# Key broadcasts by head, block exponentials in six groups, and new instruction orders in a fused two-layer cross-attention

## The diff under test

The key rows are laid out by head, scale and shift of one head next to each other, and two transfers of one row each (16 x 128 elements, to 64 partitions) replace the two transfers that each held both heads. GpSimd's multiplication and addition wait for both of them, and the slot's next broadcasts wait for the addition that last read it. In groups 3, 6, 9, 12, 14 and 15 the branch of `softmax0` that was there unused is taken: VectorE makes the negated maximum only, and ScalarE reads the scores from PSUM in eight blocks of 64 columns, with the maximum as its bias. The lists of calls of all engines and of the transfers, and the PSUM banks in them, are new.

```diff
-EXP_BY_BLOCKS = []
+EXP_BY_BLOCKS = [3, 6, 9, 12, 14, 15]
...
-        k_spread = sb("k_spread", [2 * C, SPREAD_SLOTS, 2, PAIRS * P])
-        s_spread = sb("s_spread", [2 * C, SPREAD_SLOTS, 2, PAIRS * P])
+        k_spread = sb("k_spread", [2 * C, SPREAD_SLOTS, 2, 2, PAIRS * P])
...
+        def key_rows(b, which):
+
+            by_half = rows[:, b, 8:40].rearrange("p (h z g a) -> p z g a h", h=2, z=2, a=PAIRS)
+            return by_half[:, which, 0:len(BATCHES[b]), :, :]
...
                 if at >= SPREAD_SLOTS:
-                    sp.wait_ge(ks_done, BATCHES[b - SPREAD_SLOTS][-1] + 1 - len(TURNED))
-                sp.dma_start(k_spread[:, at % SPREAD_SLOTS, :, :].rearrange("p g t -> p (g t)"),
-                             rows_dram[at, 8:24, :].rearrange("(h r) t -> h (r t)", h=2).unsqueeze(1
-                             ).broadcast_to([2, C, 8 * P])).then_inc(k_spread_in[at % SPREAD_SLOTS], 16)
-
-            def spread_s(b):
...
                     sp.wait_ge(cfT_shifted, BATCHES[b - SPREAD_SLOTS][-1] + 1 - len(TURNED))
-                sp.dma_start(s_spread[:, at % SPREAD_SLOTS, :, :].rearrange("p g t -> p (g t)"),
-                             rows_dram[at, 24:40, :].rearrange("(h r) t -> h (r t)", h=2).unsqueeze(1
-                             ).broadcast_to([2, C, 8 * P])).then_inc(s_spread_in[at % SPREAD_SLOTS], 16)
+                for h in range(2):
+                    sp.dma_start(k_spread[HALF[h], at % SPREAD_SLOTS, :, :, :].rearrange("p z g t -> p (z g t)"),
+                                 rows_dram[at, 8 + 16 * h:24 + 16 * h, :].rearrange("r t -> (r t)").unsqueeze(0
+                                 ).broadcast_to([C, 16 * P])).then_inc(k_spread_in[at % SPREAD_SLOTS], 16)
...
-                spread_in(pool, k_spread_in, g)
+                spread_in(pool, k_spread_in, g, 32)
...
-                                   blocks(k_spread[:, slot, half, :]), ALU.mult).then_inc(ks_done, 1)
+                                   blocks(k_spread[:, slot, 0, half, :]), ALU.mult).then_inc(ks_done, 1)
...
-                spread_in(pool, s_spread_in, g)
+                spread_in(pool, k_spread_in, g, 32)
...
-                                   blocks(s_spread[:, slot, half, :]), ALU.add).then_inc(cfT_shifted, 1)
+                                   blocks(k_spread[:, slot, 1, half, :]), ALU.add).then_inc(cfT_shifted, 1)
...
             scale_xt(4)
+            scale_xt(5)
             scale_kt(4)
-            scale_cf(5)
-            scale_xt(5)
+            shift_kt(4)
```

More of the change, by code:

```diff
@@ L372, in _ @@
             load_x(0)
+            load_x(1)
             load_wk()
-            load_x(1)
+            load_w128()
+            load_cf(1)
+            load_cf(2)
+            load_x(2)
+            load_x(3)
             load_wv()
-            load_x(2)
-            load_cf(1)
-            load_w128()
+            load_xt(0)
             load_wt()
-            load_xt(0)
-            load_x(3)
-            load_cf(2)
+            load_x(4)
             load_cf(3)
-            load_x(4)
+            load_x(5)
@@ L385, in _ @@
             load_cf(4)
+            load_ct(0)
             load_cf(5)
-            load_ct(0)
-            load_x(5)
             load_xt(1)
+            load_ct(1)
+            load_kt(4)
+            load_xt(2)
+            load_x(6)
+            load_kt(5)
+            load_x(7)
+            load_xt(3)
             load_cf(6)
[L391 to L394, removed]
+            load_x(8)
+            load_xt(4)
+            load_kt(6)
             load_cf(7)
-            load_x(7)
@@ L412, in _ @@
-            spread_s(3)
+            load_x(11)
+            load_x(12)
             store_rows(4)
-            load_xt(7)
+            load_xt(8)
+            spread_x(4)
             load_ct(4)
[L416 to L422, removed]
             load_cf(9)
             load_x(13)
-            spread_s(4)
+            load_kt(7)
+            spread_k(4)
+            load_kt(8)
@@ L426, in _ @@
+            store_rows(5)
+            load_xt(9)
             load_ct(5)
-            load_kt(8)
-            load_ct(6)
+            spread_k(5)
+            load_x(14)
+            spread_x(5)
             load_xt(10)
-            store(0)
             load_cf(10)
-            store_rows(5)
-            load_cf(11)
             load_xt(11)
             load_kt(9)
-            spread_x(5)
-            spread_k(5)
-            load_kt(10)
-            spread_s(5)
-            store_rows(6)
-            load_xt(12)
@@ L442, in _ @@
[L442 to L449, removed]
+            load_cf(11)
+            load_ct(6)
+            load_xt(12)
+            store(0)
+            store(1)
+            load_xt(13)
+            store_rows(6)
+            load_ct(7)
+            load_cf(12)
+            spread_x(6)
+            load_ct(8)
+            load_kt(10)
             spread_k(6)
@@ L451, in _ @@
             load_cf(13)
+            store(2)
+            load_x(15)
+            load_kt(11)
+            store(3)
             load_kt(12)
-            load_ct(8)
-            store(1)
-            store(2)
-            load_kt(13)
[L457 to L461, removed]
+            store_rows(7)
+            spread_x(7)
+            spread_k(7)
+            load_cf(14)
+            load_cf(15)
+            load_xt(14)
@@ L462, in _ @@
+            load_kt(13)
             load_ct(9)
             store(4)
-            spread_k(7)
+            load_xt(15)
             load_ct(10)
-            load_cf(15)
-            load_xt(15)
-            spread_s(7)
+            load_ct(11)
             load_kt(14)
-            load_ct(11)
+            store_rows(8)
             load_kt(15)
+            store(5)
             load_ct(12)
-            store_rows(8)
+            spread_x(8)
+            spread_k(8)
             load_ct(13)
-            spread_k(8)
@@ L476, in _ @@
[L476 to L480, removed]
             store(6)
             store(7)
+            load_ct(14)
             store(8)
@@ L619, in _ @@
             shift_kt(5)
+            scale_xt(6)
+            scale_xt(7)
+            shifts(5)
+            scale_cf(5)
+            probs0(4)
             scale_kt(6)
-            scale_xt(6)
+            shift_kt(6)
+            scale_kt(7)
             probs1(1)
-            scale_cf(6)
[L624 to L630, removed]
+            probs0(5)
+            shift_kt(7)
@@ L631, in _ @@
+            scale_kt(8)
+            probs1(2)
+            shift_kt(8)
+            scale_xt(8)
+            scale_xt(9)
+            probs1(3)
+            probs0(6)
+            probs0(7)
+            scale_cf(6)
+            shifts(6)
             scale_cf(7)
+            probs0(8)
             scale_cf(8)
-            shift_kt(7)
-            shifts(6)
+            scale_kt(9)
+            probs1(4)
+            shift_kt(9)
             scale_cf(9)
-            scale_kt(8)
-            scale_xt(8)
@@ L658, in _ @@
-            scale_cf(12)
+            probs0(9)
+            shifts(7)
+            shift_kt(10)
+            probs1(5)
+            scale_cf(11)
+            scale_cf(12)
+            probs1(6)
+            scale_kt(11)
+            shift_kt(11)
+            probs0(10)
+            scale_xt(12)
+            probs1(7)
+            scale_kt(12)
+            probs0(11)
+            shift_kt(12)
+            shifts(8)
+            probs1(8)
+            scale_xt(13)
             scale_cf(13)
-            probs1(6)
@@ L910, in _ @@
-            copy_rowsT(3, 0)
-            copy_wfc(3)
-            softmax0(2, 6)
-            copy_t0(3, 0)
-            copy_prob0T(1, 6)
+            copy_fca(7)
+            copy_prob0T(0, 6)
+            softmax0(1, 2)
+            copy_mix0(0, 6)
+            copy_wfc(2)
+            softmax0(2, 0)
+            x_logs(4)
+            copy_t0(3, 2)
+            copy_cfT(3, 3)
+            copy_prob0T(1, 7)
+            x_rstds(4)
             cf_logs(4)
+            res_logs(0)
+            res_rstds(0)
@@ new lines, in _ @@
+            gain(3, 3)
+            copy_prob0T(4, 0)
+            copy_t1(2, 6)
+            copy_t0(7, 7)
+            copy_mix0(4, 3)
+            softmax0(6, 1)
+            copy_prob1T(1, 0)
+            copy_prob0T(5, 3)
+            softmax1(2, 5)
+            copy_mix1(1, 2)
+            x_logs(7)
+            copy_t1(3, 7)
+            copy_mix0(5, 5)
+            softmax0(7, 0)
+            res_logs(4)
+            copy_prob1T(2, 7)
+            res_rstds(4)
+            softmax1(3, 0)
@@ new lines, in _ @@
+            softmax1(4, 6)
+            copy_prob1T(4, 0)
+            res_logs(6)
+            res_rstds(6)
+            copy_t1(5, 5)
+            gain(6, 6)
+            res_logs(7)
+            copy_mix1(4, 4)
+            res_rstds(7)
+            softmax0(9, 2)
+            copy_prob0T(8, 0)
+            gain(7, 4)
+            copy_mix0(8, 6)
+            copy_t1(6, 1)
+            copy_t0(10, 0)
+            cf_logs(7)
```

(415 more changed lines are left out.)

804 lines of the change are left out of this document (207 added, 597 removed).

## The program it belongs to

```python
def ln(x, g, b): return (x - mean(x)) * rsqrt(var(x) + 1e-5) * g + b
def cma(x1, x2, ...):                 # layer 0, once with x2 = c and once with x2 = f
    q, k, v = ln(x1)@Wq + bq, ln(x2)@Wk + bk, ln(x2)@Wv + bv
    return softmax(q @ k.T * 128**-0.5) @ v @ Wo + bo
res = cma(x, c, ...) + cma(x, f, ...) + x
x1  = ln(res) @ fc_W + fc_b + res
# layer 1: queries from x1, keys and values from c, without normalization
out = x1 + softmax((x1@Wq+bq) @ (c@Wk+bk).T * 128**-0.5) @ (c@Wv+bv) @ Wo + bo
```

## The kernel as it stood

| what | before |
|---|---|
| median of 3 runs (lowest, highest) | 261.52 us (259.8, 262.49) |
| profiled execution: its own time, span | 261.23 us, 259.3 us |
| busy TensorE / VectorE / ScalarE / GpSimd | 161.4 / 125.2 / 114.2 / 98.4 us |
| granted TensorE clock, mean | 0.809 |
| moved by DMA | 32.84 MB, 127 GB/s over the span |
| chain that ended last: DMA / TensorE / issue / VectorE / GpSimd | 45% / 20% / 18% / 6% / 5% |
| GpSimd's `shift_kt` (L575), idle ahead of it | 39.8 us, 39.7 us of it "issue" |
| GpSimd's `scale_kt` (L566), idle ahead of it | 64.2 us, 34.9 us of it for `k_spread` |
| ScalarE's 128x512 activation (L800), mean | 689 ns |

### Its profile

The page is one execution under the profiler, slowest core; times in us unless marked ns, Lnnn a source line. Parts: engine busy times, 40 slices in busy tenths (PEclk is TensorE's granted clock), DMA queues, the critical chain, the costliest instruction groups (busy, mean ns, idle before and its releaser), DMA issues.

```text
span 259.3 us, 6062 instructions
## 1 busy us (share of the span) xinstructions
PE 161.4 (62%) x2272; PEld 111.4 (43%) x2272; DVE 125.2 (48%) x354; ACT 114.2 (44%) x398; POOL 98.4 (38%) x121
## 2 busy tenths in 40 slices
PE   7889991382535596071999019941349151999964
PEld 7767760152313374041757016620027031676732
DVE  2899984015055279012387045913325220687773
ACT  3476782034133356030577105712408130686882
POOL 2296420713060781215840097404064124740020
PEclk9999999577558689755799858995559866899999
DMA  6999723616163071413426232724313320103014
GB/s 177 375 326 330 247 102 96 192 61 221 55 183 90 28 243 59 120 52 121 164 75 172 87 97 66 234 84 126 99 37 118 122 87 36 47 0 125 3 42 164
DMA packets 16737, 32.84 MB, mean 127 GB/s; under 512 B 1876, under 2 KB 4548, under 8 KB 16708
## 3 DMA queue, kind: packets, MB, share of 16 engines
q1 hardware_dynamic: 16276, 32.05, 37.1%
q10 hardware_dynamic: 432, 0.41, 0.6%
HBM read 28.13 MB, written 4.32 MB: 125 GB/s over the span
## 4 chain that ended last, share of the span: by engine, by line
DMA 45%; PE 20%; issue 18%; DVE 6%; POOL 5%; SPq 3%; ACT 2%; POOLq 0%; DVEq 0%; ACTq 0%
DMA s_spread<-rows_dram 19%; DMA rows_dram<-rowsT 14%; DMA cf_sb<-in_cf 5%; DMA k_spread<-rows_dram 2%; PE ps L1753 2%; DMA x_sb<-in_x 2%; PE ps L1694 2%; PE ps L1735 2%; DVE cf_stats L1179 2%; PE ps L1704 2%; PE ps L1768 2%; DMA out<-out_sb 2%; PE ps L1714 1%; PE ps L1803 1%; PE ps L1761 1%
## 5 line engine op out<-in xcount | busy, mean ns | idle before, releaser
L1694 PE MATMUL ps<-zT_sb,m 128*128 128x512 f32 x32 | 22.6, 794 | 33.3 <-POOL zT_sb L557 33.3
L566 POOL TENSOR_TENSOR ks_sb<-kt_sb,k_spread 128x512 f32<-128x512 f32 x12 | 15.1, 1266 | 64.2 <-DMA k_spread<-rows_dram 34.9
L575 POOL TENSOR_TENSOR cfT_sb<-ks_sb,s_spread 128x512 f32<-128x512 f32 x12 | 15.2, 1267 | 39.8 <-issue 39.7
L800 ACT ACTIVATE t_sb<-ps,m 128x512 f32<-128x512 f32 x16 | 11.0, 689 | 41.2 <-PE ps L1694 41.1
L1179 DVE BATCH_NORM_STATS2 cf_stats<-cf_sb 128x6 f32<-128x128 f32 x64 | 13.8, 280 | 27.6 <-DMA cf_sb<-in_cf 27.6
L1270 DVE SCALAR_TENSOR_TENSOR x1T_sb<-ps,row_bias,resT_sb 128x512 f32<-128x512 f32 x16 | 11.9, 744 | 29.8 <-PE ps L1761 29.5
L1704 PE MATMUL ps<-cfT_sb,t_sb 64*64 64x64 f32 x512 | 13.1, 252 | 14.6 <-issue 8.3
L1694 PEld LDWEIGHTS ps<-zT_sb,m 128*128 128x128 f32 x32 | 6.2, 235 | 36.5 <-POOL zT_sb L557 34.3
L855 ACT ACTIVATE exp<-ps,exp_bias 128x64 f32<-128x64 f32 x64 | 19.2, 318 | 2.7 <-DVE exp_bias L1287 2.7
L581 POOL TENSOR_TENSOR prob<-exp,rsum 128x512 f32<-128x512 f32 x16 | 16.8, 1047 | 7.9 <-DVE rsum L1223 7.9
L1704 PEld LDWEIGHTS ps<-cfT_sb,t_sb 64*64 64x64 f32 x512 | 11.1, 160 | 19.8 <-issue 19.3
(11 more groups left out here) (153 smaller groups left out, 375.0 us busy)
## 6 DMA issues: line engine op xcount, KB each, us to landing
x_sb<-in_x SPq DMA_DIRECT2D x16, 256.0 KB, 5.3
xt_sb<-in_xt SPq DMA_DIRECT2D x16, 256.0 KB, 5.4
out<-out_sb SPq DMA_DIRECT2D x16, 256.0 KB, 2.7
cf_sb<-in_cf SPq DMA_DIRECT2D x15, 256.0 KB, 6.0
kt_sb<-in_kt SPq DMA_DIRECT2D x12, 256.0 KB, 9.1
x_spread<-rows_dram SPq DMA_DIRECT2D x6, 512.0 KB, 4.7
k_spread<-rows_dram SPq DMA_DIRECT2D x6, 512.0 KB
s_spread<-rows_dram SPq DMA_DIRECT2D x6, 512.0 KB
```

What stands on the lines that cost most here:

```text
L566: pool.tensor_tensor(blocks(ks_sb[:, g % KS_SLOTS, :]), kt_sb[:, at % KT_SLOTS, :, :, :, :], blocks(k_spread[:, slot, half, :]), ALU.mult) ...
L575: pool.tensor_tensor(cfT_sb[:, g % CFT_SLOTS, :, :, :, :], blocks(ks_sb[:, g % KS_SLOTS, :]), blocks(s_spread[:, slot, half, :]), ALU.add) ...
L1694: mm(ps[:, bank, :], m0[:, 0:2 * C], zT_sb[:, g % ZT_SLOTS, :], start=True, stop=True).then_inc(t0_made, 1)
```

## Forecast, written ahead of the run

The prediction took transfers, not arithmetic, to bound the kernel where the change acts. Dense first and last stretches of 73 us plus 112 us between made 185 us; some 20 us of idle time led to 206 us, range 184 to 230.

## Measured

Change in run time: -35.5%.

The kernel after takes 171.06 us (median of 4, 167.57 to 173.54) against 261.15 us before (median of 4): a ratio of 0.645, 95% interval 0.637 to 0.654. The forecast was 206 us, 184 to 230. In this document a median takes in all executions of a kernel, a ratio only those at its faster level, and the traces of the runs with an outer dimension of two, four and eight are of executions above that level (268.7, 242.1 and 202.7 us).

What follows compares the result with a forecast made beforehand.

Steps and rivals of the forecast that it cites:

- The cause: Key and shift broadcasts: an outer dimension of two was inferred to occupy few of 16 DMA engines, holding what queues behind.
- The prediction's rival: Broadcasts slow by waiting in the one SyncE queue, not by shape: 270 us; slower by over 1% had chance 0.04.
- The store behind the broadcasts: 20 KB store of rows, held behind the broadcasts at 23.37 us, was to take 2 to 3 us.
- how dense the middle would be: The 186 us between first and last stretches: VectorE as dense as in the last (26.18 of 40.3) gives 112 us.
- The sum: Whole kernel: dense first 33 and last 40.3 us stay (73 us), the middle takes 112 us, plus some 20 us idle.
- idle time: Middle of the kernel: stores, broadcasts and in-order queues were to keep some 20 us idle on top of 112 us.
- TensorE's own time: Middle of the kernel: the 186 us were said to hold 97.4 us of TensorE work.
- Both heads together: Key broadcasts of one batch, one row per head: 5 to 7 us instead of about 18 us, in six batches.
- The block exponentials: ScalarE in six groups: eight blocks of 318 ns replace one operation of about 0.7 us, adding 11 us in all.

## Review

### Why the prediction was right in its cause and wrong in its size

**The cause held.** The prediction said that the key and shift broadcasts were slow by their outer dimension of two, which kept them on few DMA engines, and that other transfers were held behind them. With that shape alone put back into the new kernel the time was 265.2 us; with the new shape alone put into the old kernel it fell from 261 to 192.1 us. The size of the outer dimension sets the time:

| outer dimension of the key broadcasts | time, us | DMA share in windows without work, broadcasts under way | first key broadcast in the chain, us | packets of one batch under way, us |
|---|---|---|---|---|
| 2 (both heads in one transfer) | 265.2 | 0.13 | 27.12 | 21.2 to 22.2 |
| 4 | 236.1 | 0.25 to 0.26 | 21.69 | 15.8 to 20.9 |
| 8 | 201.7 | 0.46 | 13.39 | 9.7 to 12.9 |
| 16 | 166.1 | no such window read | 9.18 | 5.1 to 6.6 |
| 64 (the kernel after) | 171.1 | no such window read | 10.24 | 5.7 to 6.8 |

The first four rows are the kernel after with only this pattern changed; the first moves rows of 4 KB, the others rows of 8 KB. The last column is from the trace's records of single packets; with a dimension of two it has only the two batches in which no other broadcast ran beside them. That is the main cause of the outcome: before, each batch's 1 MB of key rows went through two of sixteen DMA engines at about 50 GB/s, some 20 us in part of which the engines ran dry, and transfers issued behind them landed late. The prediction's rival, that the broadcasts were slow by waiting in the one transfer queue and not by shape, falls with the same runs: with dimensions of 4, 8, 16 and 64 the queue holds the same transfers in the same order, and the kernel takes 236, 202, 166 and 171 us. The Trainium skill, "DMA: Bandwidth & Descriptors", section "Why a DMA increments its semaphore by 16 and not by 1", states the rule: a transfer runs on the largest number of engines up to 16 that divides the slowest dimension (not counting one of size 1) of source and destination alike. By that rule a source of 2 x 64 rows into 128 partitions runs on two; the shares of 0.13, 0.25 and 0.46 for dimensions of 2, 4 and 8 agree (two, four and eight sixteenths are 0.125, 0.25 and 0.5).

The chain understates these broadcasts. It ends the shift broadcast of one batch at 75.61 us and shows "issue" later, up to GpSimd's addition that reads it (kernel before):

```profile
61.04 14.57 DMA s_spread<-rows_dram
75.61 1.02 POOL cfv_sb L542
76.63 8.41 issue
85.04 1.26 POOL cfT_sb L575
```

The trace's packets say otherwise: the 128 packets that, by their order and size, are this shift broadcast ran from 73.6 to 84.4 us, so nearly all of this "issue" was the wait for them. The prediction gave the broadcasts 19% of the span from the chain and did not ask what its 18% of "issue" were.

**The store behind the broadcasts.** The prediction read the 20 KB store, up to 23.37 us in the chain, as waiting on the same few engines. The packets show it. A store is 40 rows, 40 packets of 512 bytes. In the kernel before, 32 packets of the second store had moved by 42.5 us; the other 8 moved between 55.7 and 56.7 us, just as the broadcasts ahead of them ended (31.8 to 56.6 us). The next store, at 89.5 us, met no broadcast and moved all 40 within 0.2 us. With an outer dimension of four, 16 of the 40 were left to the end of the broadcasts, with eight 32, which is four packets for each engine the broadcasts hold; in the kernel after, each store's 40 moved within 1.2 us. Of the 23.37 us, 7.98 were the issuing instruction itself. With the old shape put back, the store takes 15.56 us of the chain in one place; in the kernel after it is not in the chain. How long the transfer queue waits for it, in all, times, longest us, first before (L334, L343), then after (L336, L346):

```profile
SPq L334 <- DMA rows_dram<-rowsT: 21.5, 4, 12.5
SPq L343 <- DMA rows_dram<-rowsT: 9.6, 1, 9.6
```

```profile
SPq L336 <- DMA rows_dram<-rowsT: 6.6, 2, 5.6
...
SPq L346 <- DMA rows_dram<-rowsT: 2.0, 1, 2.0
```

**The step that failed: how dense the middle would be.** The sum took 73 us for the first and last stretches, which held (33.0 and 40.1 us), 112 us for the stretch between, the middle, by giving VectorE the density of the last stretch (26.18 of 40.3 us, 65%), and 20 us of idle time on top. The middle took 94.5 us, with VectorE busy 77.6 us of it (82%) and TensorE 83.1 us (88%). So the last stretch was the wrong measure: there most transfers are over (DMA share 0.17), and what is left of the last groups probably runs one step after another, which was not tested. The first stretch was nearer: VectorE was busy 26.34 of its 33 us (80%), by which the 72.7 us that the sum had for VectorE in the middle are 91 us. And idle time was counted twice, once in the density and once as 20 us: 132 us in all for the 94.5 measured.

**TensorE's own time was taken as fixed.** The sum had 97.4 us of it in the middle; it became 83.1 us for about as many matmuls (1,345 against 1,319). Before, the granted clock was 0.66 to 0.87 in the stretches of the middle, and it fell to 0.50 after TensorE had stood idle; after, it is 1.00 in three of the four stretches and 0.87 in the other. The same 128x512 product took 794 ns on average before and 642 ns after. The idle time that went away thus gave back some 14 us of TensorE's time as well.

**The broadcasts moved as fast as estimated, and landed later.** Both heads together were to take 5 to 7 us. Their packets were under way for 5.7 to 6.8 us a batch; from issue to landing the median is 8.4 us. Part of that is covered by work: GpSimd's multiplications waited 7.7 us for these broadcasts in the whole span.

**The block exponentials.** The prediction added 11 us to ScalarE, eight mean durations for each operation that they replace; that was too much, as the eight overlap. The groups of ScalarE and VectorE that write the exponentials of layer 0 and the differences (xcount | busy us, mean ns | idle before), first two views of the kernel after, then two of the kernel before:

```profile
L797 ACT ACTIVATE exp<-ps,max 128x64 f32<-128x64 f32 x48 | 10.5, 343 | 1.5 <-DVE max L1196 1.5
L801 ACT ACTIVATE exp<-diff 128x512 f32<-128x512 f32 x10 | 6.3, 633 | 1.5 <-DVE diff L1202 1.5
```

```profile
L1202 DVE TENSOR_TENSOR diff<-ps,max 128x512 f32<-128x512 f32 x10 | 6.8, 680 | 0.1
```

```profile
L813 ACT ACTIVATE exp<-diff 128x512 f32<-128x512 f32 x16 | 10.1, 634 | 0.3 <-DVE diff L1214 0.2
```

```profile
L1214 DVE TENSOR_TENSOR diff<-ps,max 128x512 f32<-128x512 f32 x16 | 11.0, 685 | 0.2
```

48 blocks at a mean of 343 ns would be 16.5 us; they kept ScalarE busy for 10.5. It gained 6.7 us of work (16.8 against 10.1) and VectorE lost 4.2. Without the blocks the kernel takes 172.6 us, which four executions of each can't tell from 171.1 us.

**The orders.** The prediction gave them no part of their own. With the old orders and no blocks the new shape gave 192.1 us; as no worth of the blocks is shown, nearly all of the 21 us from there to 171.1 us belongs to the new orders, with the PSUM banks in them. With the old shape they gain nothing (265.2 against 261 us): here the order paid only once the transfer that everything waited for was quick. Which of the moved calls bring the 21 us was not tried.

### What to carry to other kernels

Look at the slowest dimension of both sides of every transfer: a leading dimension of two, even over 128 partitions, can confine it to two of sixteen engines, and a split into transfers whose outer dimension is a multiple of 16 (16 and 64 were tried) undoes that. Here it needed no more transfers than before, twelve of 512 KB. In a profile the sign is a stretch of long waits with a DMA share near a small number of sixteenths, and other, small transfers that land late. When a stall of that kind is forecast to go, size the stretch by an engine's density in a stretch that still has transfers, not by the tail, and add no idle time that the density already holds; in this one case that comes within 4 us of the measured stretch.

### What the runs showed of the hardware that was not expected

The rate did not grow in proportion to the engines: windows without work, with the broadcasts under way, moved 51 to 52 GB/s on two engines (about 26 each), 57 to 90 on four (14 to 22 each) and 131 on eight (about 16 each). In the kernel after, a window with broadcasts and other loads under way is all but fully busy and moves less than the loads of the start. Window by window (same columns as above):

```profile
4.00:17.00 13.00, 12.57 (x107) 9.93 (x105) 11.11 (x38) 6.64 (x23) 7.34 (x13) 1.00 1.02 358
...
50.00:54.00 4.00, 4.00 (x21) 2.20 (x21) 3.48 (x9) 2.45 (x11) 2.51 (x4) 1.00 0.95 194
```

That the engines read one row of HBM at once does not explain it alone. The x broadcasts of the kernel after do so too, with eight to eleven packets under way at once on average, and their 4 KB packets took a median of 166 ns (25 GB/s each), as the 4 KB packets of the kernel before did (162 ns). The 8 KB packets of the key broadcasts took 605 ns (14 GB/s each) in the kernel after, 576 on four engines and 618 on eight. So the length of the row is the difference that is left; no run changed it by itself, and the cause stays open.
